# A transformer kernel on one core: the attention layer's step order, its batch edges, and where its split weights are kept

## The edit

Five things change, all in `layer0`:

1. **Step order on PE**: GU first, then values, turn, D, fold, turn of the pair, scores, second turn, W, P.
2. **Step order on ACT and DVE** to match: ACT evicts a projection right behind the exponentials of its own step and ahead of weight splits; tanh stands at the start of a step. DVE starts a step with the addition of W and the projection's low half; the addition of D and `comb` stand ahead of neg_max; the scaling of the heads' outputs is moved into the next step.
3. **Edges**: 11 slots instead of 13. The first three tiles of `x` go to a buffer of their own (`x_early`), loaded during the last steps; statistics and root of a tile stand a slot earlier, the normalization stands at the end of a slot, ahead of the slot of its transposes.
4. **Weights**: in batch 0 each piece is split as before and the pair of halves is stored to HBM (512 KB). In batches 1 to 3 SP loads the pair straight into its place; ACT and POOL do nothing for it. PE waits for the load's semaphore.
5. Semaphores for the pairs.

```diff
-    HEAD_SLOTS, TAIL_SLOTS = 13, 10
+    HEAD_SLOTS, TAIL_SLOTS, EARLY = 11, 10, 3
...
+        XE = sb("x_early", [P, EARLY, D])
...
-                for s in range(HEAD_SLOTS if b < batches else TAIL_SLOTS):
+                for s in range(0 if b else -EARLY, HEAD_SLOTS if b < batches else TAIL_SLOTS):
                     yield b - 1 if b else None, STEPS + s, b if b < batches else None, s
                 if b < batches:
                     for i in range(STEPS):
-                        yield b, i, None, None
+                        more = i >= STEPS - EARLY and b + 1 < batches
+                        yield b, i, b + 1 if more else None, i - STEPS if more else None
...
+                if pair_at(i):
+                    gb["W", b, i] = len(gb)
                 if proj_at(i):
                     gb[("P", b) + proj_at(i)] = len(gb)
-                if pair_at(i):
-                    gb["W", b, i] = len(gb)
...
+                def store_halves(v):
+                    sp.wait_ge(s_wl, piece[v] + 1)
...
+                        sp.dma_start(split_d[piece[v]], both(v)).then_inc(s_ws[slot_of(v)], 16)
...
+                def load_halves(v):
+                    kind, b, a, c = v
+                    first = piece[kind, 0, a, c]
+                    sem_, count = halves_stored(v)
+                    sp.wait_ge(sem_, count - (32 if kind == "wv" else 16))
...
+                        sp.wait_ge(s_gbf, gb[user_before(v)] + 1)
+                        sp.dma_start(both(v), split_d[first]).then_inc(sem_, 16)
...
                     for v in pieces_at(b, i, hb, s):
-                        load_piece(piece[v] + 3)
+                        if v[1] == 0:
+                            load_piece(piece[v] + 3)
+                            store_halves(v)
+                        else:
+                            load_halves(v)
...
-                        if proj_at(i - 1):
-                            proj_high(b, *proj_at(i - 1))
+                        if i < STEPS and i % 2 == 0:
+                            act.wait_ge(s_gbf, gb["GU", b, i] + 1)
+                            act.activation(sg[:, :], gbank("GU", b, i), ACT.Tanh, scale=0.5).then_inc(s_tanh, 1)
...
+                    if b is not None and proj_at(i):
+                        proj_high(b, *proj_at(i))
...
                     for v in pieces_at(b, i, hb, s):
-                        piece_high(v)
+                        if v[1] == 0:
+                            piece_high(v)
...
                 for b, i, hb, s in phases():
                     if b is not None:
+                        if i < STEPS:
+                            gate_up(b, i)
                         g = group_at(i)
...
-                    if hb is not None and 3 <= s < 3 + NT:
-                        t = s - 3
+                    if hb is not None and 1 <= s < 1 + NT:
+                        t = s - 1
                         pe.wait_ge(s_xn, hb * NT + t + 1)
...
                     if b is not None:
-                        if i < STEPS:
-                            gate_up(b, i)
+                        if has_down(i):
+                            down(b, i)
```

More of the change, by code:

```diff
@@ L272, in layer0 @@
         s_wh, s_wl = sem("z_w_high"), sem("z_w_low")
+        s_ws = {(kind, n): sem(f"z_split_{kind}_{n}") for kind, slots in
+                (("w1", 2), ("w3", 2), ("qk", 2), ("w2", 4), ("wo", 1), ("wv", 1)) for n in range(slots)}
         s_xl = [sem(f"z_x_pair{i}") for i in range(NT // 2)]
@@ L383, in layer0 @@
             for v in pieces_at(b, i, hb, s):
-                piece[v] = len(order)
-                order.append(v)
+                uses[slot_of(v)] = uses.get(slot_of(v), 0) + 1
+                nth[v] = uses[slot_of(v)]
+                if v[1] == 0:
+                    piece[v] = len(order)
+                    order.append(v)
         def gbank(*key):
@@ L866, in down @@
                         pe.wait_ge(s_hl, b * UNITS + 2 * p + 2)
[L867 removed]
+                        for q in range(2):
+                            pe.wait_ge(*halves_ready(("w2", b, p // 2 * 2 + q, 0)))
                     out = open_bank("D", b, i)
```

245 lines of the change are left out of this document (138 added, 107 removed).

## The computation

```python
xn = layernorm(x)                                 # over the last axis
q, k, v = xn @ wq.T, xn @ wk.T, xn @ wv.T         # 8 heads, two score maps per head
attn = softmax(s1 + causal) - softmax(s2 + causal) * lmbda
o = attn @ v                                      # per head
o = o * rsqrt(mean(o*o over groups of 8) + 1e-6) * (1 - L_INIT)
x = x + o @ wo.T + fwht(silu(xn @ W1.T) * (xn @ W3.T)) @ W2.T
```

## Where the time went without the edit

| | us |
|---|---|
| median of 3 timed runs | 3774.03 (3768.78 to 3781.55) |
| profiled execution, its own time | 3770.78 |
| span of its instructions | 3769.0 |
| PE busy | 3183.8 (84%) |
| DVE / ACT / POOL busy | 1951.8 / 1364.2 / 1859.7 |
| mean granted clock of PE, as a share of 2.4 GHz | 0.940 |

### Profiler output for the unedited kernel

How to read it: one execution, slowest core, us unless ns; L and a number is a source line. 1 busy time by engine, 2 the same in 40 slices (tenths; PEclk the granted TensorE clock), 3 DMA queues, 4 the chain that set the end, 5 groups by cost and what they waited for, 6 DMA issues and landing times. The chain is left out here.

```text
span 3769.0 us, 46728 instructions
## 1 busy us (share of the span) xinstructions
PE 3183.8 (84%) x16049; PEld 2443.1 (65%) x16049; DVE 1951.8 (52%) x3951; ACT 1364.2 (36%) x2989; POOL 1859.7 (49%) x1707
## 2 busy tenths in 40 slices
PE   2899999899999979999989999995888983088776
PEld 0677777677777767777767777773776762044443
DVE  6355556645565655655664556565544655811110
ACT  2344444344444424444443444443323321022221
POOL 3256667646576645765773657654222241033333
PEclk9899999999999999999999999997998986589998
DMA  5211111321111141110123111103121111099897
GB/s 156 83 37 43 40 37 43 106 71 45 31 43 45 40 134 40 40 48 29 40 84 98 43 37 40 42 21 121 54 70 67 58 64 60 18 266 246 240 245 177
DMA packets 251183, 301.99 MB, mean 80 GB/s; under 512 B 19664, under 2 KB 168016, under 8 KB 250320
## 3 DMA queue, kind: packets, MB, share of 16 engines
q1 hardware_dynamic: 236624, 263.49, 22.3%
q0 software_dynamic: 14336, 35.66, 4.5%
HBM read 233.46 MB, written 65.57 MB: 79 GB/s over the span
## 5 line engine op out<-in xcount | busy, mean ns | idle before, releaser
L799 ACT ACTIVATE probs<-score_ps,neg_max 128x640 f32<-128x640 f32 (+7 forms) x512 | 374.4, 738 | 363.0 <-DVE neg_max L660 362.5
L690 POOL TENSOR_TENSOR probs<-probs 128x512 f32<-128x512 f32 (+3 forms) x384 | 383.4, 1013 | 10.7
L685 POOL TENSOR_SCALAR probs<-probs,comb 128x512 f32<-128x512 f32 (+3 forms) x384 | 230.0, 607 | 309.2 <-DVE comb L596 301.3
L660 DVE TENSOR_REDUCE neg_max<-score_ps 128x2 f32<-128x256 f32 (+7 forms) x256 | 346.5, 1353 | 58.9 <-PE score_ps L915 55.2
L694 POOL TENSOR_TENSOR out_root<-out_root,neg_half 128x16 f32<-128x16 f32 x128 | 371.8, 2907 | 5.7 <-DVE out_root L630 5.7
L552 DVE TENSOR_TENSOR layer_sum<-product_ps,layer_sum 128x512 f32<-128x512 f32 x384 | 262.4, 684 | 44.7 <-PE product_ps L61 41.6
L912 PE MATMUL score_ps<-keys_all,queries_all 64*128 64x512 f32 (+3 forms) x2304 | 277.2, 363 | 0.0
L539 DVE TENSOR_TENSOR attT<-turn_ps,attT 128x512 fp32r<-128x512 f32 (+3 forms) x384 | 211.6, 551 | 84.5 <-ACT attT L720 84.3
L720 ACT ACTIVATE attT<-turn_ps 128x512 fp32r<-128x512 f32 (+3 forms) x384 | 188.2, 490 | 142.8 <-PE turn_ps L825 142.8
L912 PEld LDWEIGHTS score_ps<-keys_all,queries_all 64*128 64x128 f32 x2304 | 187.8, 185 | 74.0 <-issue 44.7
L59 PE MATMUL product_ps<-xT_hi,w_up 128*128 128x512 f32 x512 | 211.6, 413 | 28.3 <-DVE queries_all L559 20.2
(11 more groups left out here) (248 smaller groups left out, 7676.3 us busy)
## 6 DMA issues: line engine op xcount, KB each, us to landing
e_gate_up<-in_w_gate_dram SPq DMA_DIRECT2D x64, 384.0 KB, 4.0
e_gate_up<-in_w_up_dram SPq DMA_DIRECT2D x64, 384.0 KB, 5.4
e_down<-in_w_down_dram SPq DMA_DIRECT2D x64, 384.0 KB, 6.8
w_stage<-in_wqk_dram SPq DMA_DIRECT2D x64, 256.0 KB, 3.1
w_stage<-in_w1T_dram SPq DMA_DIRECT2D x64, 256.0 KB, 2.6
w_stage<-in_w3T_dram SPq DMA_DIRECT2D x64, 256.0 KB, 2.7
values_by_head<-hidden_split SPq DMA_DIRECT2D x32, 512.0 KB, 3.2
w_stage<-w_transformed SPq DMA_DIRECT2D x64, 256.0 KB, 2.7
```

What stands on the lines that cost most here:

```text
L660: dve.tensor_reduce(nmax[:, i % 2, :], score_tile(i % NT), AX.X, ALU.max, negate=True)\
L685: pool.tensor_scalar(PR[:, r, 1, c], PR[:, r, 1, c], comb[:, i % 4:i % 4 + 1], 1.0, ALU.mult, ALU.mult)\
L690: pool.tensor_tensor(PR[:, r, 0, c], PR[:, r, 0, c], PR[:, r, 1, c], ALU.add).then_inc(s_comb, 1)
L799: act.activation(PR[:, i % 2, q, 0:(j + 1) * P], score_tile(j)[:, q, :], ACT.Exp, bias=nmax[:, i % 2, q:q + 1], accum_out=sums[:, i % 16, ...
```

## Measured

Run time went down by 2.5%.

The changed kernel takes **3680.48 us** (median of 4 runs, 3674.73 to 3685.57) against 3774.57 us for the kernel before, run beside it (3768.78 to 3781.55): a ratio of 0.975, 95% interval 0.9727 to 0.9772. That is 94 us less; the forecast was 3657, 24 us lower still. The profiled execution took 3674.73 us, its span is 3672.8 us.

The account below looks back on a forecast made before the run. PE was taken as the engine to watch in layer 0, held up by dependency waits. Steps 57, edges 36, head 20 and tail 2 gave 115 us off 3771, so 3656, forecast as 3657; range 3600 to 3725.

Parts of the forecast that it names:

- Head of batch 0: Start of layer 0: shorter slots bring the first scores at 141 instead of 160.8 us, 20 us gained (10 to 27).
- Edges: Between batches: fewer slots and earlier normalization shorten each edge from 90.2 to 78 us, 36 us over three edges.
- The ring: Edges: PE, ACT, DVE and PE wait on one another through x's normalization, 2.3 us on average; early normalization removes it.
- Steps: The 64 steps of each batch: 36 from evictions plus 29 from values minus 8 lost, 57 us gained together.
- rival (b): PE never waits in the steps and the edges run at PE's pace: 3597 us, chance 0.10.
- Evictions ahead of the splits: Steps: projections evicted behind the exponentials, gate/up first; all 48 waits for queries_all and keys_all go, 36 us gained.
- values behind gate/up: Steps: PE reaches the values product later, so 28 of 32 waits for attT go, 29 us gained.
- Stored pairs: Batches 1 to 3: loading stored weight pairs spares ACT and POOL the splits, but counts no gain of its own.
- D's addition ahead of the pair's low half: DVE in pair steps: the down product's addition delays what PE wants next, 12 heads x 0.7 = 8 us lost.
- rival d: Pair steps: comb on DVE collides with POOL's work, up to 85 us lost, 3742 us; chance 0.08.
- Late comb (c): Steps: later comb was costed at 0; the rival had POOL's queue make PE wait, 3848 us at 1.5 us, chance 0.07.
- Late pair loads (e): Batches 1 to 3: PE waits 1 us for each of 3 x 72 pieces, 3873 us; chance 0.03.

Follow-up runs that it names:

- run 3: The changed kernel with the normalization of x moved back behind the values' low half at the next slot's start: 3716.60 us.
- run 6: The changed kernel with the three early slots taken out of the previous batch's last steps and made slots of the edge: 3689.60 us.
- run 12: The kernel before with only ACT's projection eviction moved directly behind the exponentials, ahead of the weight splits: 3781.54 us, ratio 1.0015.
- run 5: The changed kernel with ACT evicting each projection's high half at the next step's start again, ahead of the tanh: 3684.99 us.
- run 1: The changed kernel with weights split again in every batch and no stored pairs: 3717.87 us.
- run 9: The kernel of run 8 with weights split in every batch and no stored pairs: 3628.72 us.
- runs 7: The changed kernel with the pair's scaling moved from DVE to POOL and batch 0's w_out split four steps earlier: 3636.12 us.
- run 8: The kernel of runs 7 (scaling on POOL, early w_out split) with DVE's addition of the down product behind the pair's low half: 3610.61 us.
- run 10: The changed kernel with only DVE's addition of the down product moved behind the pair's low half, scaling still on DVE: 3648.54 us.
- run 11: The kernel of run 8 with reciprocal and comb at the start of DVE's step, ahead of the gate product: 3609.70 us.

## Looking back

### Why the prediction held, point by point, and where it did not

The time lies in the range and near the forecast, 24 us above it. By stages (first mask, steps, edges, rest) the gain is 23 + 32 + 37 + 4 = 96 us of span, against 20 + 57 + 36 + 2. So the head and the edges carry the forecast; the steps, half of its sum, came out at little more than half, and by another mechanism than the one it named. Of its signs the waits for queries and keys are gone and attT is down to 5; steps 5 to 7 of a pair head are 9.9, 9.0 and 10.3 us for 9.8, 8.4 and 10.2.

**Head of batch 0, 20 us: right.** 23 us, and run 3 gives back 19 of them by the normalization's place alone. The clock there is 0.97.

**Edges, 36 us: right in size, half right in cause.** 77.5, 77.5 and 77.0 us for the 78 laid out by hand. The ring that the prediction named is 5 of the 12 us (run 3), the early slots another 5 (run 6); the prediction had given it nearly all. Its average wait of 2.3 us is a misreading: it holds the 26.3 us of the first load. In an edge the waits of the ring were 1.35 us each, 10.8 in all.

**Steps, 57 us: mis-sized; 32.** Six us are a slip of mine: one down product a batch (1.47 us) now stands ahead of the last mask instead of behind it, so it leaves the edge, which the hand layout counted, and enters the steps, which the sum left out. Of the 51 that remain the batches gave 1.9, 11.9, 10.5 and 7.6, for 12.8 each. Batch 1 is nearly as forecast. Batch 0 falls 11 short, its splits standing ahead of the tanh; batches 2 and 3 lose 1.4 to 1.6 us for each of three half clocks at second steps of pair heads. Part of the miss is in the sum itself: the waits laid out for a pair head (0.6, 0.6, 0.7, 0.5 and five of 0.1 or 0.2) add up to 2.9 to 3.4 us and not to 2.3, which makes the cost of 8 us 16 to 22 and the steps' gain 43 to 49. (In rival (b) the edges should give 90 us by its own bound of 30 an edge, not 60, and the cases called faster add up to 0.90, not 0.89; nothing here rests on these.)

**Evictions ahead of the splits, 36 us: wrong as a cause.** All 48 waits went, as the prediction said they would, but the eviction's place has hardly a share in it: alone it brings nothing (run 12), and put back it costs 4.5 us at most (run 5). The waits go because gate/up stands first, so PE wants the projection's bank 2.7 us later. And a wait that goes is not its time gained: run 1 has the new order without these waits, and no gain. The same run answers the 29 us of **values behind gate/up**: the waits for attT ahead of the values are gone from its steps too. No run tests that part alone.

**Stored pairs, no gain of their own: wrong.** Without them the steps gain nothing (run 1, 37 us in all). The prediction looked only for what stands ahead of the eviction. It did not follow the splits to the tanh behind them, and from there over DVE's gate product and scaling to the map's low half. Its own hand layout had the pair's turn wait 0.6 us at a pair head's first step; it is 1.3 in batch 1 and 1.7 with splits, the fold waits another 0.5 there, and the half clock adds 3 us in two steps. The price is of the chain, not of the split: with the chain shortened, the splits cost a third (run 9).

**D's addition ahead of the pair's low half, 8 us: too small, by a path that was not followed.** Where the scaling is off DVE, the addition costs 2.2 us a batch (runs 7 and 8, batches 1 to 3), 9 in four, the size forecast. With the scaling on DVE it costs 6.1 in batch 1, and 32 us in all (run 10): it holds `comb`, `comb` holds POOL, and POOL's split then stands in the way of the scaling.

**Collisions (rival d): right in kind, on another instruction.** `comb` fell from 471 ns on average to 214. The scaling of heads_out took its place beside POOL's split, from 411 to 550 (groups by line: count, busy us, mean ns of one; first before, then after):

```profile
L596 DVE SCALAR_TENSOR_TENSOR comb<-exp_sums,lam_sum,sum_recip 128x1 f32<-128x1 f32 x256 | 120.6, 471 | 5.7
L609 DVE SCALAR_TENSOR_TENSOR heads_out<-heads_out,out_root 128x128 f32<-128x128 f32 x128 | 52.6, 411 | 1.4 <-POOL out_root L694 1.4
```

```profile
L671 DVE SCALAR_TENSOR_TENSOR heads_out<-heads_out,out_root 128x128 f32<-128x128 f32 x128 | 70.4, 550 | 22.8 <-POOL out_root L758 22.6
L706 DVE SCALAR_TENSOR_TENSOR comb<-exp_sums,lam_sum,sum_recip 128x1 f32<-128x1 f32 x256 | 54.7, 214 | 0.6
```

**Late comb (c), costed at 0: it has a price, though not the one feared.** PE waits for POOL's probs 3.8 us in all, but POOL's queue, 0.6 us later for it, holds the scaling (run 10). Once the scaling is off DVE, comb's place is free (run 11).

**Late pair loads (e): absent.** PE waits for no w_ load in the steps.

Left open: why a wait of 1.28 us at 1741 us brings the clock to 0.5 for 3.4 us when one of 1.29 us at 865 us does not. No run here tells that apart.

### What to carry to other kernels

A wait in the profile says where PE stands, not what its removal is worth: edit that one cause alone, or follow the next thing PE needs (here a turn, four instructions down DVE's queue) before counting it as gained. When work is taken off an engine that nobody waits for, trace each of its instructions to what is queued behind it, up to the bottleneck; and in an in-order queue put first what the bottleneck waits for, and see which other queue the rest holds up (one addition of 0.69 us cost 25 us in run 8 and 32 in run 10). Parts of a change that clear the same chain do not add: measure the square of with and without.

### What the runs showed of the hardware that I had not expected

- The granted clock falls to half inside steps in which PE is 98% busy: 3.4 us at 0.50 behind a wait of 1.28 us that ended at 1741.04 in the trace after, 6.8 us at three pair heads of run 1's batch 1 behind 1.7. The first of these (windows view, the clock third from the right):

```profile
1741.90:1745.30 3.40, 3.12 (x11) 2.48 (x10) 1.90 (x5) 1.19 (x5) 3.18 (x4) 0.50 0.01 2
```

  A product of 2.75 us then takes 3.2 to 4.4. With waits of 0.7 or less at that place (run 8, and batches 1 to 3 of run 10) it never fell.
- POOL does the scaling of 128 x 128 in 0.41 us; DVE's 0.28 is shorter, but becomes 0.83 to 1.39 in the trace after when a POOL subtraction is under way that ends later.
